# Weighted sums of two groups of heads back to back, and the pieces of other products placed anew

## The diff under test

`add_pv` is no longer called once in each group, for the group before it. It is called twice in a row in the even groups 2 to 14, for the two groups before, and once more twice in a row behind the last group: eight places an element in place of sixteen. The pieces of `PLACES` move: most of the odd groups now hold three pieces, the even groups from 2 on one or none at all beside the two sums. GpSimd's splits of lin2's input (`SPLIT_AT`) move from groups 9 and 11 to 8 and 10. The products and their number are unchanged.

```diff
         PLACES = {(gr, at): w for gr, at, *w in (
-            (0, 0, "F", 2), (0, 1, "F", 3), (1, 0, "Q", 2), (1, 1, "Q", 3), (2, 0, "F", 4), (2, 1, "F", 5),
-            (3, 0, "Q", 4), (3, 1, "Q", 5), (4, 0, "F", 6), (4, 1, "F", 7), (5, 0, "Q", 6), (5, 1, "Q", 7),
-            (6, 0, "F", 8), (7, 0, "V", 0), (7, 1, "V", 1), (8, 0, "F", 9), (8, 1, "F", 10), (9, 0, "V", 2),
-            (9, 1, "V", 3), (10, 0, "F", 11), (11, 0, "N", 0), (11, 1, "F", 12), (12, 0, "F", 13), (12, 1, "N", 1),
-            (13, 0, "F", 14), (14, 0, "R", 0), (14, 1, "F", 15))}
-        SPLIT_AT = (0, 2, 4, 6, 9, 11)
+            (0, 0, "F", 2), (0, 1, "F", 3), (1, 0, "Q", 2), (1, 1, "Q", 3), (1, 2, "F", 4), (2, 2, "F", 5),
+            (3, 0, "Q", 4), (3, 1, "Q", 5), (3, 2, "F", 6), (4, 2, "F", 7), (5, 0, "Q", 6), (5, 1, "Q", 7),
+            (5, 2, "F", 8), (6, 2, "F", 9), (7, 0, "V", 0), (7, 1, "V", 1), (7, 2, "F", 10), (9, 2, "F", 11),
+            (9, 0, "V", 2), (9, 1, "V", 3), (10, 2, "F", 12), (11, 0, "N", 0), (11, 1, "F", 13), (12, 0, "N", 1),
+            (13, 0, "F", 14), (13, 2, "R", 0), (14, 2, "F", 15))}
+        SPLIT_AT = (0, 2, 4, 6, 8, 10)
...
                     for j in range(4):
                         if cur and gr + 1 < G:
                             scores(4 * gr + 4 + j)
-                        if j == 1 and cur and gr >= 1:
+                        if j == 1 and cur and gr >= 2 and gr % 2 == 0:
+
+                            add_pv(gr - 2)
                             add_pv(gr - 1)
                         at = (0, None, 1, 2)[j]
                         if (gr, at) in PLACES:
...
                 if cur:
+                    add_pv(G - 2)
                     add_pv(G - 1)
```

## The computation

```python
# x: (32, 512, 256) float32, 16 heads of 16, feed-forward width 1024
x = x + attn_layer(layernorm(x))      # as below
x = x + ffn_layer(layernorm(x))       # gelu_tanh(x W1 + b1) W2 + b2, times the router's top-2 weight sum

def attn_layer(src):
    q, k, v = src @ in_proj_w.T + in_proj_b, split in three, per head
    scores = einsum('bthd,bshd->bhts', q, k) / sqrt(16)
    attention = softmax(scores, axis=-2)                  # over t, the queries' axis
    post = einsum('bhts,bshd->bthd', attention, v)
    post = gelu(post) / sqrt(512)
    x = layer_norm(src + post @ out_w.T + out_b)
    return layer_norm(x + gelu(x @ lin1_w.T + lin1_b) @ lin2_w.T + lin2_b)
```

## Baseline

| | |
|---|---|
| time, median of 3 | 3301.16 us |
| profiled execution, its own time | 3289.54 us |
| span of its trace | 3287.1 us |
| TensorE (PE) busy | 3152.9 us, 96% |
| VectorE (DVE) busy | 2474.0 us, 75% |
| ScalarE (ACT) busy | 2279.4 us, 69% |
| GpSimd (POOL) busy | 2120.0 us, 64% |
| score matmuls (line 508) | 2048, 784.9 us busy |
| weighted-sum matmuls (line 524) | 4096 records, 547.1 us busy |
| mean granted clock of TensorE | 0.987 |

### One profiled run, no edit

How to read it: one execution, slowest core, us unless ns; L and a number is a source line. 1 busy time by engine, 2 the same in 40 slices (tenths; PEclk the granted TensorE clock), 3 DMA queues, 4 the chain that set the end, 5 groups by cost and what they waited for, 6 DMA issues and landing times.

```text
span 3287.1 us, 69513 instructions
## 1 busy us (share of the span) xinstructions
PE 3152.9 (96%) x19616; PEld 2291.7 (70%) x19616; DVE 2474.0 (75%) x4979; ACT 2279.4 (69%) x5410; POOL 2120.0 (64%) x2523
## 2 busy tenths in 40 slices
PE   5779999999999999999999999999999999999998
PEld 3456677776677776677776677776677776677777
DVE  4668777778777778777778777788777787777773
ACT  3657776667776667776668776668766678766763
POOL 4766666666666666666666666666666666666553
PEclk8889999999999999999999999999999999999999
DMA  6333333233322233322333332333332333332300
GB/s 187 78 86 90 104 83 74 74 88 89 102 77 71 79 92 89 102 77 66 81 89 96 97 82 61 85 89 96 94 83 62 86 89 96 91 84 58 74 27 20
DMA packets 171249, 275.31 MB, mean 84 GB/s; under 512 B 13876, under 2 KB 63160, under 8 KB 171192
## 3 DMA queue, kind: packets, MB, share of 16 engines
q1 hardware_dynamic: 171192, 274.61, 32.0%
HBM read 173.89 MB, written 100.66 MB: 84 GB/s over the span
## 4 chain that ended last, share of the span: by engine, by line
PE 78%; issue 8%; DVE 7%; ACT 3%; POOL 2%; DMA 0%; DVEq 0%; ACTq 0%; SPq 0%; POOLq 0%
PE score L462 17%; PE score L508 15%; PE bl L473 14%; PE pv L524 14%; PE ql L462 7%; PE ql L452 4%; PE pv L462 3%; ACT E L788 2%; PE ql L581 2%; DVE negmax L965 1%; DVE y L1071 1%; DVE y L1081 1%; DVE mv L922 1%; PE ql L444 1%; DVE stats L915 1%
## 5 line engine op out<-in xcount | busy, mean ns | idle before, releaser
L965 DVE TENSOR_REDUCE negmax<-score 128x1 f32<-128x512 f32 x2048 | 1319.5, 685 | 338.4 <-PE score L508 333.3
L788 ACT ACTIVATE E<-score,negmax 128x512 f32<-128x512 f32 x2048 | 1384.8, 693 | 110.5 <-DVE negmax L965 98.8
L508 PE MATMUL score<-qst,kst 128*128 128x512 f32 x2048 | 784.9, 432 | 22.3 <-ACT E L788 14.7
L1268 POOL TENSOR_TENSOR rZ<-Z,minus_c 128x4 f32<-128x4 f32 x480 | 486.0, 1012 | 493.6 <-ACT E L788 492.6
L508 PEld LDWEIGHTS score<-qst,kst 128*128 128x128 f32 x2048 | 363.5, 188 | 478.5 <-ACT E L788 450.5
L524 PE MATMUL pv<-E,vpad 128*32 128x512 f32 x4096 | 547.1, 606 | 12.5 <-POOL vpad L1275 8.6
L473 PEld LDWEIGHTS bl<-W,hs 128*128 128x128 f32 x3072 | 434.6, 189 | 36.9 <-POOL hs L1249 6.1
L473 PE MATMUL bl<-W,hs 128*128 128x256 f32 x3072 | 448.6, 281 | 5.0 <-POOL hs L1249 5.0
L788 ACT ACTIVATION_READ_ACCUMULATOR E<-score,negmax 128x1 f32 x2048 | 429.8, 210 | 0.0
L462 PE MATMUL score<-xT,F 128*128 128x512 f32 x1536 | 378.4, 402 | 0.0
L462 PEld LDWEIGHTS score<-xT,F 128*128 128x128 f32 x1536 | 286.4, 190 | 115.5 <-issue 50.3
(11 more groups left out here) (138 smaller groups left out, 4678.6 us busy)
## 6 DMA issues: line engine op xcount, KB each, us to landing
qst<-q_scratch SPq DMA_DIRECT2D x256, 256.0 KB, 6.1
kst<-k_scratch SPq DMA_DIRECT2D x256, 256.0 KB, 4.1
k_scratch<-aT SPq DMA_DIRECT2D x192, 256.0 KB
q_scratch<-aT SPq DMA_DIRECT2D x128, 256.0 KB
xin<-in_x SPq DMA_DIRECT2D x32, 512.0 KB, 3.6
xr<-in_x SPq DMA_DIRECT2D x32, 512.0 KB, 3.5
out<-x SPq DMA_DIRECT2D x64, 256.0 KB, 2.2
g<-in_f SPq DMA_DIRECT2D x4, 512.0 KB, 7.4
```

The lines of the kernel that those rows point to most:

```text
L508: pe.matmul(SB[j][:], kst[:, par, j, sc * P:(sc + 1) * P], qst[:, 4 * half + j, :], start=True, stop=True).then_inc(s_score, 1)
L788: act.activation(E[:, t % ES, :], SB[t % 4][:], ACT.Exp, bias=negmax[:, t:t + 1], accum_out=Z[:, t // 4, t % 4:t % 4 + 1]).then_inc(s_exp, 1)
L965: dve.tensor_reduce(negmax[:, t:t + 1], SB[t % 4][:], AX.X, ALU.max, negate=True).then_inc(s_max, 1)
L1268: pool.tensor_tensor(rZ[:, gr % 2, :], Z[:, gr, :], minus_c[:], ALU.pow).then_inc(s_rz, 1)
```

## Expected

The prediction took TensorE to bound the score stage; 77 us saved by pairing sums less 25 us given back made 52 us, so 3249 us, range 3212 to 3292.

## On the chip

New time over old: 0.9974, so close to no change.

The changed kernel takes 3291.63 us (median of 7 runs, 3288.41 to 3295.69) beside 3301.16 us before (7 runs, 3292.74 to 3303.67). The ratio is 0.9974, with a 95% interval of 0.9964 to 0.9984: faster by 0.26%, about 8.6 us. The profiled execution took 3295.69 us, with a span of 3293.4 us and a mean granted clock of 0.977, against 3287.1 us and 0.987 for the profiled execution before. That one took 3289.54 us, less than any of the 7 runs before, so the two spans do not stand for the two kernels; the ratio does.

What follows compares the result with a forecast made beforehand.

Steps and rivals of the forecast that it cites:

- What holds the engine: Score stage: TensorE sets the pace, busy 15.73 of 16.00 us; each turn costs about 0.10 + 0.11 us beside the sum.
- The size of the gain a pair: Weighted sums on TensorE: pairing saves an estimated 0.3 us a pair, 77 us with 8 pairs and 32 elements.
- What waits take back: Score stage: lumpy load, four score banks and later exponentials, plus a lost tail filler, cost a third, 25 us.
- The prediction's 52 us: Whole kernel: net saving forecast, 77 us from paired sums less 25 us given back.
- The way to the other side: Score stage: held, then bunched exponentials make TensorE wait over 0.4 us a pair, ending near 3330 us; slower given 0.12.

## Looking back

### Why the prediction missed the size

**Main cause.** The change made the order of the work about 42 us better, and TensorE's clock took about 34 us of that back; 8.6 us were left. Behind the router's 16 narrow matmuls the granted clock falls to half in 18 of 25 elements of the changed kernel, against 1 of 25 before, for 3.4 us each. Two scores and a pair of weighted sums then take 4.06 us in place of 2.49. With the router's matmuls 256 columns wide in place of 16, in the same order, with the same instructions and waits, the half clock is gone and the kernel takes 3256.1 us, 1.3% below the kernel before; the same replacement in the kernel before leaves it at 3298.1 us. The 42 us between these two are what the order is worth. Counted in the traces, 23 such stretches in the steady part of the changed kernel at 1.6 us are 37 us, and 2 in the kernel before are 3 us.

**What holds the engine: right.** The prediction said that TensorE sets the pace of the score stage and that turning into and out of the 32-column matmuls costs it 0.10 + 0.11 us each time. A pair holds TensorE 2.06 us where two single sums took about 2.40. The Trainium skill says in "TensorEngine Tiling (Array Packing)", section Key Properties, that a change of the tiling mode drains TensorE. The traces fit that, with 0.10 us lost on the way in and 0.11 on the way out.

**The size of the gain a pair: a little low.** It was put at 0.3 us and measured about 0.34, or 2.7 us an element in place of 2.4 over the 8 pairs.

**What waits take back: right in kind, low in size.** A third was to be lost to lumpy load between four score banks. Two scores start 0.23 us apart where nothing waits. In an element at full clock four distances are over 0.5 us in the changed kernel and two before, and hold 1.9 and 0.9 us of waiting. Elements at full clock that are also alike in one GpSimd instruction (see what stays open) got 1.44 us shorter: from 99.38 us (5 elements) to 97.94 (6), and from 98.77 (19) to 97.33 (1). So of the 2.7 us 1.3 were given back, nearer a half: 1.0 in these waits, the rest not traced further. The 1.44 us times 32 are 46 us, and the pair of kernels with the wide router measured 42. The prediction's 52 us is near to it, in part by luck: a gain put too low and a loss put too low make up for each other. With the clock held, the gain would have been four fifths of the forecast.

**The step that failed: the clock was left out.** The sum took every TensorE duration at full clock, as the windows of the kernel before show it (1.00), and had no term for a clock that the new order might lose; the runs put that term at about 34 us. It had waits in it as time only. But the waits stand right ahead of the router: in the changed kernel about 0.65 us of waiting lies among the three scores ahead of the router, where before there was 0.08. The router's place alone is not enough: with single sums and the new places, no wait right ahead of it, the clock stayed at 1.00, and so it did with the router between lin2 and the feed-forward (3276.2 us, 0.69% below before). With the router put back to its old place behind longer waits, 1.1 us in place of 0.65, 19 of 25 elements had half clock and the kernel was 0.70% slower than before. So in this kernel it took narrow matmuls and waits together: without the one or the other at most 1 of 25 elements lost the clock. The profile's busy share doesn't show it: TensorE was busy 2.83 of the 3.00 us ahead of the drop. The Trainium skill says in "TensorE: Matmul & The Clock Gate", section What's actually happening, that a hardware block sets the clock by how busy TensorE has been of late. These runs agree in that the clock fell by what TensorE did just ahead. But the records' busy share does not tell the two cases apart: with 256 columns TensorE was busy 2.83 of the 3.00 us at the same place too, and only with 16 did the clock fall.

**The way to the other side: real, but not what happened.** Bunched exponentials that make TensorE wait more than it gains were named with 3330 us. The pairs with all pieces at their old places do just that: their elements at full clock are 0.87 us longer than before, 28 us in all, which ends near the 3330 us. The half clock, in 16 of 25 elements there, doubles the loss, and the kernel is 1.85% slower. The new places avoid the waits: by themselves they are 0.14% slower than before, yet with them the pairs pay.

**What stays open.** The same sequence keeps the clock in 7 of 25 elements; what decides that was not tried. The trace of the changed kernel has a pattern in it. From element 2 to element 30 its half-clock stretches start 98.99 us or twice that apart and never otherwise; in elements 4 to 28 one with it takes 99.41 us and one without 97.86, and 18 and 7 of them average 98.97. So how many elements are hit may depend on the length of an element beside the waits. The length by itself doesn't explain it: with the wide router 25 elements in a row take about 97.9 us and none loses the clock, where the changed kernel never has two such elements in a row. Whether another length would spare more elements, with the same waits and the narrow router, was not tried.

A smaller loss isn't settled either. One `rstd` on GpSimd, which VectorE and then TensorE wait for, takes 0.73 us in some elements and 1.33 in others. In the profiled executions it was the long one in 19 of elements 4 to 28 of the changed kernel and in 6 before. It costs TensorE about 0.6 us each time, as elements at full clock show (98.77 and 99.38 us before, 97.33 and 97.94 in the changed kernel), so about 10 us between these two executions. It may be part of why executions of one kernel differ, and it may have taken a few us of the gain; no experiment was made on it.

### What to carry to other kernels

A schedule on TensorE has two prices, the time that it waits and the clock that it keeps. Look for narrow matmuls, and do not let waits gather ahead of them as they did here; put them among dense work, or make them wide where that costs little. Runs of small-tile matmuls are cheaper together than apart, but the pieces between have to be dealt out again so that the engine that feeds them is never behind; grouping alone cost about 61 us here, 28 in waits and 33 in clock. Where an expected gain is missing, compare the granted clock of the two profiles, and the distance between like instructions, before looking for waits.

### What the hardware showed that was not expected

Making the 16 matmuls of an element 16 times wider, from 1.73 to 1.88 us for all 16, made the changed kernel 1% quicker (3291.6 to 3256.1 us), because the clock stayed up behind them. And a GpSimd power of two numbers a partition, with all else the same, has two durations. Timelines of the changed kernel, one element of each kind, GpSimd and then VectorE:

```profile
819.41 0.73 POOL L1205 TENSOR_TENSOR rstd<-veps,half_c 128x2 f32<-128x2 f32 x1
```

```profile
820.29 2.68 DVE L1084 TENSOR_SCALAR y<-y,mv,rstd 128x256 f32<-128x256 f32 x2
```

```profile
918.36 1.33 POOL L1205 TENSOR_TENSOR rstd<-veps,half_c 128x2 f32<-128x2 f32 x1
```

```profile
919.84 2.68 DVE L1084 TENSOR_SCALAR y<-y,mv,rstd 128x256 f32<-128x256 f32 x2 [0.73 <-POOL rstd L1205]
```

VectorE starts 0.88 us behind the short one's start and 1.48 us behind the long one's, and in the second case its own row names the `rstd` that it waited for.
